# Opening of a four-layer kernel reordered: batch 0 normalised first, its maximum scores ahead of batch 1's transposes and queries

## The diff under test

Four orders change. VectorE normalises batch 0 as soon as its own moments are there, and takes batch 1's moments behind that; batch 2's moments move from before the key rotation to behind the values. ScalarE takes one square root per batch for batches 0 and 1, and GpSimd waits for batch 1's by a semaphore of its own. On TensorE, in the first attention only, the values and the maximum scores of batch 0 come ahead of batch 1's transposes and queries. ScalarE rounds batch 0's queries ahead of copying batch 1's tokens there. Four semaphores are kept for the first attention alone.

```diff
--- before.py
+++ after.py
@@ -217,7 +217,7 @@
         pool_step = sem("pool_step")
         zeroed = sem("zeroed")
         moments_ready = [sem(f"moments_ready{n}") for n in range(4)]
-        deviation_ready = sem("deviation_ready")
+        deviation_ready, rstd1_ready = sem("deviation_ready"), sem("rstd1_ready")
         xn_dve = [sem(f"xn_dve{n}") for n in range(4)]
         xn_pool = [sem(f"xn_pool{n}") for n in range(4)]
         xn_psum = [sem(f"xn_psum{n}") for n in range(4)]
@@ -233,14 +233,15 @@
                 self.k_bank = score_bank[1 - a]
                 self.v_bank = (TX, ring[2])[a]
                 self.scale = float(D // self.heads) ** -0.5
-                self.ctx_psum = sem(f"ctx_psum_{a}")
-                self.ctx_t_ready = sem(f"ctx_t_ready_{a}")
+                if a == 0:
+                    self.ctx_psum = sem("ctx_psum")
+                    self.ctx_t_ready = sem("ctx_t_ready")
+                    self.k_bd_dve = sem("k_bd_dve")
+                    self.v_raw_ready = sem("v_raw_ready")
                 self.k_psum = sem(f"k_psum_{a}")
                 self.k_rot_ready = sem(f"k_rot_ready_{a}")
-                self.k_bd_dve = sem(f"k_bd_dve_{a}")
                 self.k_bd_pool = sem(f"k_bd_pool_{a}")
                 self.v_psum = sem(f"v_psum_{a}")
-                self.v_raw_ready = sem(f"v_raw_ready_{a}")
                 self.v_bd_ready = sem(f"v_bd_ready_{a}")
                 self.ring_filled = sem(f"ring_filled_{a}")
                 self.ring_read = sem(f"ring_read_{a}")
@@ -588,13 +589,17 @@
             if L.a == 0:
                 pe_project_keys(pe, L)
             pe_project_q(pe, L, n, 0)
-            pe_transpose_tokens(pe, n, 1, sum_bank)
             if L.a == 0:
                 pe_project_values(pe, L)
+                keys_ready(0)
+                for i in range(L.hg):
+                    pe_max_scores(pe, L, 0, i)
+            pe_transpose_tokens(pe, n, 1, sum_bank)
             pe_project_q(pe, L, n, 1)
-            keys_ready(0)
-            for i in range(L.hg):
-                pe_max_scores(pe, L, 0, i)
+            if L.a == 1:
+                keys_ready(0)
+                for i in range(L.hg):
+                    pe_max_scores(pe, L, 0, i)
             for g in range(2):
                 pe_scores(pe, L, 0, g)
             pe.wait_ge(load["csm"], 16)
@@ -648,8 +653,12 @@
                 nc.scalar.activation(q_tr[b % 2][:, :], q_t[b % 2][:, :], ACT.Copy).then_inc(L.qr_ready, 1)
 
             tokens(0)
-            tokens(1)
-            rounded_q(0)
+            if L.a == 0:
+                rounded_q(0)
+                tokens(1)
+            else:
+                tokens(1)
+                rounded_q(0)
             for b in range(B):
                 rows_m = 2 * L.heads
                 act.wait_ge(L.m_psum, b + 1)
@@ -779,21 +788,25 @@
             act.wait_ge(moments_ready[n], b + batches)
             nc.scalar.activation(ln_s[:, span], moments[:, span, 1], ACT.Sqrt, bias=eps[:, 0:1]).then_inc(deviation_ready, 1)
 
-        def inverse_deviation(dve, chain, n, b, batches=1):
+        def inverse_deviation(dve, chain, n, b, batches=1, ready=None):
 
             span = slice(TPB * b, TPB * (b + batches))
             r, a, v = rstd[:, span], ln_a[:, span], ln_v[:, span]
             dve.wait_ge(moments_ready[n], b + batches)
             chain.step(nc.vector.tensor_scalar(v, moments[:, span, 1], EPS, None, ALU.add))
-            dve.wait_ge(deviation_ready, n + 1)
+            dve.wait_ge(deviation_ready, 1 + b if n == 0 else n + 2)
             chain.step(nc.vector.reciprocal(r, ln_s[:, span]))
             chain.settle()
             chain.step(nc.vector.scalar_tensor_tensor(a, r, -0.5, r, ALU.mult, ALU.mult))
             chain.settle()
             chain.step(nc.vector.tensor_tensor(a, a, v, ALU.mult))
             chain.settle()
-            chain.step(nc.vector.scalar_tensor_tensor(r, a, 1.5, r, ALU.add, ALU.mult))
-            chain.settle()
+            last = nc.vector.scalar_tensor_tensor(r, a, 1.5, r, ALU.add, ALU.mult)
+            if ready is None:
+                chain.step(last)
+                chain.settle()
+            else:
+                last.then_inc(ready, 1)
 
         def dve_normalise(x, n, t):
             nc.vector.tensor_scalar(xn[:, t, :], x[:, t, :], moments[:, t, 0:1], rstd[:, t:t + 1],
@@ -862,7 +875,7 @@
                                      k32("crow")[:, 4 * half:4 * half + 4][:, :, None].to_broadcast([P, 4, D]),
                                      ALU.mult).then_inc(c_one_ready, 1)
 
-            pool.wait_ge(xn_dve[0], 1)
+            pool.wait_ge(rstd1_ready, 1)
             pool_apply(pool, chain, x_in, 0, 1)
             pool.wait_ge(load["c32"], 16)
             pool.wait_ge(att[0].k_rot_ready, 1)
@@ -966,7 +979,8 @@
             get(b_col[:, :], ins["b_col"], "b_col")
             act.wait_ge(zeroed, 1)
             load_table(ACT.Sqrt)
-            act_deviation(act, 0, 0, 2)
+            act_deviation(act, 0, 0)
+            act_deviation(act, 0, 1)
             load_table(ACT.Exp)
 
             act.wait_ge(att[0].ctx_psum, 1)
@@ -1044,13 +1058,12 @@
 
             dve.wait_ge(load["x0"], 16)
             dve_moments(chain, 0, x_in, 0)
+            inverse_deviation(dve, chain, 0, 0)
+            for t in range(TPB):
+                dve_normalise(x_in, 0, t)
             dve.wait_ge(load["x1"], 16)
             dve_moments(chain, 0, x_in, 1)
-            inverse_deviation(dve, chain, 0, 0, 2)
-            for t in range(TPB):
-                dve_normalise(x_in, 0, t)
-            dve.wait_ge(load["x2"], 16)
-            dve_moments(chain, 0, x_in, 2)
+            inverse_deviation(dve, chain, 0, 1, ready=rstd1_ready)
             dve.wait_ge(load["c32"], 16)
             dve_rotate_keys(dve, chain, att[0])
 
@@ -1060,6 +1073,8 @@
                     dve_first_keys(dve, att[0])
                 elif step == 1:
                     dve_values(dve, att[0])
+                    dve.wait_ge(load["x2"], 16)
+                    dve_moments(chain, 0, x_in, 2)
                 else:
                     dve.wait_ge(load["x3"], 16)
                     dve_moments(chain, 0, x_in, 3)
```

## The computation

```python
x = x + _L0_xattn_ref(_layernorm(x, axis=-1), ctx_1024, ...)   # 16 heads of width 8
x = x + _L0_ffn_ref(_layernorm(x, axis=-1), ...)               # 8 experts, top 256 tokens each
x = x + _L1_xattn_ref(_layernorm(x, axis=-1), ctx_1024, ...)   # 8 heads of width 16
x = x + _L1_ffn_ref(_layernorm(x, axis=-1), ...)

def _layernorm(x, axis=-1, eps=1e-05):
    m = jnp.mean(x, axis=axis, keepdims=True)
    v = jnp.var(x, axis=axis, keepdims=True)
    return (x - m) / jnp.sqrt(v + eps)

# in _L0_xattn_ref, b=4, sq=512, skv=32
    q = rope((x_q @ wq.T + bq)); k = rope((x_kv @ wk.T + bk)); v = x_kv @ wv.T + bv
    scores = jnp.einsum('bqhd,bkhd->bhqk', q, k) / jnp.sqrt(HD)
    attn = jax.nn.softmax(scores, axis=-1)
    ctx = jnp.einsum('bhqk,bkhd->bqhd', attn, v)
    return ctx @ wo.T + bo
```

## The kernel as it stood

| what | value |
|---|---|
| time, median of 3 runs | 246.21 us (246.09 to 248.39) |
| profiled execution, its own time | 247.93 us |
| its span in the trace | 246.1 us |
| busy PE / DVE / ACT / POOL | 178.6 / 146.5 / 65.5 / 123.1 us |
| chain that ended last | PE 37%, issue 19%, DVE 17%, POOL 13%, DMA 7%, ACT 4% |
| granted TensorE clock, 12 to 14 / 14 to 16 / 26 to 28 us | 0.50 / 0.69 / 0.50 |
| granted TensorE clock, 16 to 24 us | 1.00 |
| VectorE busy, 16 to 20 / 20 to 22 us | 3.93 of 4.00 / 2.00 of 2.00 us |
| TensorE busy, 22 to 24 / 24 to 26 us | 0.86 of 2.00 / 0.41 of 2.00 us |

### Its profile

The page is one execution under the profiler, slowest core; times in us unless marked ns, Lnnn a source line. Parts: engine busy times, 40 slices in busy tenths (PEclk is TensorE's granted clock), DMA queues, the critical chain, the costliest instruction groups (busy, mean ns, idle before and its releaser), DMA issues.

```text
span 246.1 us, 3286 instructions
## 1 busy us (share of the span) xinstructions
PE 178.6 (73%) x1162; PEld 114.7 (47%) x1170; DVE 146.5 (60%) x370; ACT 65.5 (27%) x128; POOL 123.1 (50%) x227
## 2 busy tenths in 40 slices
PE   5696889899998577587859974900026879899954
PEld 5462335463695463233437973800034434564644
DVE  2899889899452888897600110200068495866674
ACT  2410425244246021000004441400003143243340
POOL 3368598454370370000077888888003817184780
PEclk9979799999999979977988998865557899999995
DMA  6999990020205100000022233344650000000014
GB/s 213 361 426 414 422 342 2 0 70 18 87 3 170 11 4 0 0 3 0 0 48 57 45 44 44 35 34 45 176 170 0 1 1 3 0 0 3 0 43 128
DMA packets 22655, 21.06 MB, mean 86 GB/s; under 512 B 3952, under 2 KB 20720, under 8 KB 22256
## 3 DMA queue, kind: packets, MB, share of 16 engines
q1 hardware_dynamic: 19392, 18.11, 21.3%
q0 software_dynamic: 2816, 2.16, 6.8%
q10 hardware_dynamic: 432, 0.59, 0.7%
HBM read 15.55 MB, written 5.31 MB: 85 GB/s over the span
## 4 chain that ended last, share of the span: by engine, by line
PE 37%; issue 19%; DVE 17%; POOL 13%; DMA 7%; ACT 4%; another core or an unknown queue 0%; SPq 0%; DVEq 0%; POOLq 0%; ACTq 0%
PE bank L500 7%; PE bank L468 5%; POOL y_even L905 5%; POOL y_odd L905 4%; PE bank L561 4%; PE bank L570 3%; PE bank L1247 3%; DMA y_odd<-xn_t,slot_token 3%; PE bank L1359 2%; PE bank L479 2%; DVE xn L799 2%; DMA x_in<-in_x 2%; PE bank L439 2%; DVE stats L770 2%; DVE m_max L704 2%
## 5 line engine op out<-in xcount | busy, mean ns | idle before, releaser
L893 POOL DMA_INDIRECT w<-dispatch_rows,slot_token x16 | 15.6, 975 | 35.7 <-DVE slot_token L1180 31.1
L1233 PE MATMUL bank<-zero 128*128 128x128 f32 x40 | 9.0, 422 | 26.1 <-DVE moments L773 23.2
L500 PE MATMUL bank<-q_t,k_bd 128*128 128x512 f32 x48 | 24.8, 605 | 0.1
L1186 DVE TENSOR_SCALAR xn_t<-bank,w 128x128 f32<-128x128 f32 x16 | 4.9, 347 | 33.0 <-PE bank L1369 30.7
L468 PE MATMUL bank<-xn_t,w_att 128*128 128x512 f32 x32 | 18.6, 710 | 4.1 <-ACT xn_t L639 4.1
L1233 PEld LDWEIGHTS bank<-zero 128*128 128x128 f32 x40 | 8.6, 328 | 26.2 <-issue 23.4
L577 PE MATMUL bank<-csm 128*128 128x512 f16 x64 | 18.9, 443 | 2.1 <-ACT m_t L656 2.1
L663 ACT ACTIVATE probs<-bank 128x512 f32<-128x512 f32 x24 | 14.3, 597 | 16.2 <-PE bank L507 13.0
L704 DVE TENSOR_REDUCE m_max<-bank 128x16 f32<-128x512 f32 x24 | 15.4, 682 | 3.6 <-PE bank L479 3.6
L808 POOL TENSOR_SCALAR ln_v<-moments 128x4 f32<-128x4 f32 x9 | 2.0, 221 | 29.7 <-DVE moments L773 29.6
L829 POOL TENSOR_TENSOR xn<-x_in,moments 128x512 f32<-128x512 f32 x6 | 6.7, 1109 | 20.3 <-DVE xn L799 20.0
(11 more groups left out here) (153 smaller groups left out, 421.0 us busy)
## 6 DMA issues: line engine op xcount, KB each, us to landing
w2t<-in_w2t SPq DMA_DIRECT2D x1, 2048.0 KB, 12.0
w<-in_w SPq DMA_DIRECT2D x1, 2048.0 KB, 16.4
w_down<-in_w_down SPq DMA_DIRECT2D x1, 1536.0 KB, 22.7
x_in<-in_x SPq DMA_DIRECT2D x4, 256.0 KB, 5.9
y_odd<-zero SPq DMA_DIRECT2D x1, 1024.0 KB, 25.0
dispatch_rows<-xn SPq DMA_DIRECT2D x4, 256.0 KB, 2.4
y_even<-x_mid SPq DMA_DIRECT2D x4, 256.0 KB, 2.8
x_in<-y_even SPq DMA_DIRECT2D x4, 256.0 KB, 5.0
```

The source lines that it names most:

```text
L500: nc.tensor.matmul(score_bank[v % 2][:, :], k_bd[:, b, g * P:(g + 1) * P], q_t[b % 2][:, :], start=True, stop=False)
L893: P_.indirect_dma_start(rows[:, c, :], None, dispatch, bass.IndirectOffsetOnAxis(ap=slot_token[:, c:c + 1].bitcast(U32), axis=0)).then_inc ...
L1233: nc.tensor.matmul(TX[:, 0:P], zero[:, :], zero[:, :], start=True, stop=True)
```

## Forecast, written ahead of the run

A chain over several engines, not one, bounds the kernel around the change. 2.4 us lost before the maxima's transposes, less about 0.7 us back, nets 1.7 us, passed on by the PE-bound remainder: 247.9 us, range 246.0 to 250.0.

## On the chip

Run time went up by 2.3%.

The changed kernel took 253.34 us (median of 10 runs, 250.74 to 254.06), the kernel before 247.17 us beside it (10 runs): ratio 1.0227, 95% interval 1.0178 to 1.0275. By the ratio it is slower by about 5.6 us. The profiled execution took 253.81 us with a span of 252.0 us. The ratios here leave disturbed runs out (one of 573.86 us with the order alone among them); since a run can also be long because TensorE's clock fell in it, the medians of all runs stand beside them in the table of the experiments.

A forecast was written before the change was run, and what follows sets the result against it.

The forecast's parts named there:

- Opening: Batch 0's normalisation ends at 8.0 us instead of 11.7, but its token copy starts at 11.7 instead of 12.24: 0.5 us gained.
- Batch 2's moments ahead of the maxima: On VectorE, 1.25 us of moments between values and maxima: first maximum starts 0.7 us later, near 20.4 us.
- The series behind the fourth matmul: On TensorE, batch 1's transposes, copy, queries and exact scores follow it: maxima's transposes at 26.8 instead of 24.44 us, 2.4 lost.
- The clock: TensorE's granted clock does not fall to 0.50 at 26 to 28 us; named only in the way to no loss.
- The strongest other way: No loss: TensorE keeps its clock, four fillers take 0.9 instead of 1.91 us, maxima split runs alone; 246.0 us, no own chance.
- The return: Batch 1's maxima split (0.90 and 1.11 us beside GpSimd, 0.2 each alone) overlaps GpSimd less: about 0.7 us back.
- The rest of the kernel: The PE-bound remainder behind the opening passes on the net loss of 1.7 us.

The follow-up runs named there:

- the order alone: Kernel before with only TensorE's and ScalarE's new order (batch 0's maximum scores ahead of batch 1's transposes and queries): ratio 1.0068 on chip 1, 1.0148 on chip 2.

## Looking back

### Why the prediction missed

The prediction was 247.9 us, slower by 1.7 us against 246.21; the kernel is slower by about 5.6 us. The main cause: two parts of the change together. On TensorE batch 1's transposes, queries and exact scores now stand in series behind batch 0's fourth maximum-score matmul, with waits ahead of it; and on VectorE batch 2's moments now stand ahead of the maxima that this matmul waits for. In all three profiled executions of the change the series then ran at half clock. With the old order on TensorE and ScalarE and the rest of the change kept, the time was that of the kernel before (ratio 0.9984). With the new order kept and only batch 2's moments put back, it was nearly so (1.0021, against 1.0212 for the whole change on the same chip; 1.0055 on another). With the whole change kept and TensorE's waits filled with matmuls on zeros, which held its clock at 1.00, the ratio was 1.0091 on that same chip.

- Opening: the forecast gave 0.5 us to the earlier normalisation, since the Exp table load stands behind both square roots. Measured: the load at 9.40 us (forecast 9.5), the token copy at 11.48 us instead of 12.24, 0.76 us gained. Right in its reason, and 0.26 us too small. The forecast that four tiles take 1.1 us without GpSimd beside them was right too (1.11 against 2.70 us). The Trainium skill, "GPSIMD Engine Reference", section "1. Specifications", says that GpSimd shares its SBUF interfaces with VectorE and contends with part of its instructions; the trace agrees, 2.70 us with both at work and 1.11 us alone.
- Batch 2's moments ahead of the maxima: first maximum forecast at 20.4 us, measured 20.48. Right in its place, wrong in its price. The forecast counted a delay of 1.25 us minus the lead. With the moments put back alone the ratio fell from 1.0212 to 1.0021 on one chip, 4.7 us (4.3 by the medians). In the traces of that chip it brought the maxima's transposes 4.00 us sooner, of which 0.79 us came without a change of clock. The delay also stretched TensorE's wait ahead of the fourth matmul from 0.32 to 1.41 us.
- The series behind the fourth matmul: this step failed, and in the size of its terms only. The forecast summed transposes 0.6, copy 0.6, queries 1.94 and scores 1.88 us and came to 26.8 us for the maxima's transposes. (Behind the first maximum's end at 21.0 us these add up to 26.0 us; the other 0.8 us, for the fourth matmul and the hand-overs, it did not name.) Measured were 1.05, 0.60, 3.78 and 2.33 us, with the fourth matmul itself at 0.79 instead of 0.50: 3.0 us more in the terms, and the transposes at 29.57 us, 2.8 us later than forecast. The durations were rows of a stretch at clock 1.00 and were carried into a stretch at 0.50. At full clock, in the kernel with the waits filled, the same chain started the transposes at 26.19 and 26.56 us, near the forecast.
- The clock: it was named only as a gain. The strongest other way was that TensorE, fed up to the maxima's transposes, would keep full clock, and the four filler matmuls behind them would take 0.9 instead of 1.91 us. They did take 1.02 us, but ahead of them the clock fell to 0.50. The forecast looked at TensorE's work after 21 us and not at what the reorder takes out before: from 16 to 20 us it was busy for 3.96 us before and 1.14 us after. The Trainium skill, "TensorE: Matmul & The Clock Gate", section "HAM oscillation — how this bites in real kernels", describes a burst of matmuls that runs slow because a wait ahead of it let the clock drop. The traces agree in part: 0.50 behind the waits and 1.00 with the waits filled, but here it was no single long wait (the longest was 2.64 us, then 1.41 and 0.69), and the kernel before with only TensorE's and ScalarE's new order had three shorter waits (1.4, 0.3 and 0.7 us), once with the clock at 0.50 behind them and once at 1.00.
- The return: forecast 0.7 us from a maxima split with less of GpSimd beside it. Between the maxima's transposes and the first residual sum 1.17 us came back (5.13 to 3.96 us), and most of it was the clock: the four filler matmuls took 1.02 instead of 1.91 us. Batch 1's maxima split took 0.58 and 1.00 us instead of 0.90 and 1.11, which is 0.43 us.
- The rest of the kernel: forecast to pass the loss on as it is. At the first residual sum the loss was 3.96 us where 1.7 had been forecast; in time it was about 5.6 us. No trace places the 1.6 us between. The stretch ahead of the second attention alone varied from 16.76 to 20.61 us between executions of the changed kernel.

Shown is that the order is needed for the loss, that filling the waits, which held the clock, gives back 1.2 points of the ratio (1.6 us by the medians), and that batch 2's moments on top of the order make up 1.9 points (4.3 us by the medians). These two overlap and do not add. That the moments cost so much because the longer waits bring the fall more often is argued: the clock had fallen in three of three profiled executions of the change, in one of two with the moments back, and in one of two with the order alone. How often it falls in the timed runs wasn't recorded and stays open, and so does which of the waits brings it down: with the old order on TensorE a wait of 1.16 us ahead of the same matmul left it at 1.00.

### What to carry to other kernels

When work moves behind a wait on TensorE, look at what it leaves empty ahead of that wait, and price the moved work at both clocks; the rows of its old place hold only for the clock of that place. Independent matmuls (here the next batch's queries) are worth most where TensorE would otherwise wait, and an operation that filled a wait on VectorE can cost several times its length once it stands ahead of something that TensorE waits for (here 1.25 us of moments and 4.3 us by the medians). Two changes that cost nothing or little one at a time can cost more together: the layer norm part was free on the old order and not on the new one. Freeing an engine early brings only as much as the next engine's program order lets through, here a table load placed behind the later of two square roots.

### What the runs showed of the hardware

One kernel, with nothing changed, had two courses: with the order alone the clock at 22 to 24 us was 0.50 in one execution and 1.00 in another, and the maxima's transposes started at 28.81 and 26.04 us. The same was seen with batch 2's moments put back (28.73 and 25.77 us). In both cases the two executions were on different chips, so the chip is not excluded as the reason. The Trainium skill, "TensorE: Matmul & The Clock Gate", section "What's actually happening", says that the monitor's window runs freely and is not reset at a kernel's start, so that the point of change moves between runs; the traces fit that, with one kernel on either side of it (0.50 and 1.00), but do not show it to be the cause.

Ten extra matmuls made a kernel faster. On one chip the kernel with them took a median of 250.32 us and the one without 251.92 us.
